# First FFN up product in the second unit, no zero-state work in the first block, no last-state work in the last block

### What does this kernel compute?

```python
def layer(x):                                  # x: 2 x 2048 x 512
    xn = layernorm(x)
    # Mamba2 branch, 16 heads of 64, state 128
    xb, z = split(xn @ in_proj_w.T)
    xb = silu(causal_conv4(xb) + conv_b)
    X, dt, B, C = split(xb @ x_proj_w.T)
    dt = softplus(dt @ dt_proj_w.T + dt_proj_b)
    Y = ssd(X * dt, -exp(A_log) * dt, B, C)    # the scan starts from a zero state;
    Y = (Y + X * D) * silu(z)                  # its final state is not returned
    attn = Y @ out_proj_w.T
    # FFN: every weight is quantised to -1, 0, 1 by the mean of its magnitudes
    hidden = sigmoid(xn @ q(w1).T) * (xn @ q(w2).T)
    return x + attn + hidden @ q(w3).T
```

### Which lines change?

- Blocks 1 to 7: `ffn_up(b, 0)` on TensorE goes from the end of unit 6 to unit 1, behind the state update. ScalarE's and VectorE's parts of it stay where they were.
- Block 0, units 0 to 3: the state is zero. The read of it (L581), its scaling on VectorE and GpSimd, and the state's decay are left out; the state is written, not added to; `scan` takes the skip term directly. The memsets of the states are gone.
- Block 7, units 4 to 7: the state update and all that feeds it is left out, as is the splitting of the state from unit 4 on.
- Signs: the order of `prep` is a little other (the third sum earlier), and the last two steps beside the FFN take one and three signs, not two and two. The last of them run behind `turned(b + 1)` and `hid_lo(b, kf - 1)` on VectorE.
- Last block: the down products of chunks 2 and 3 run one after the other, not interleaved.

```diff
+FEWER = {"off_mm": 4, "yoff": 4, "sd": 4, "y_skip": 4}
+BESIDE_FFN = [2, 2, 2, 2, 2, 2, 2, 1, 3]
 def at(block, name, n):
-    return block * PER[name] + n + 1
+    return block * PER[name] + n + 1 - FEWER.get(name, 0)
...
-    prep = list(kinds("O M O M O M O M  O M O M O M O M  M M M S M M M B  T M T M T M M M  T M T M T M T S "
-                      "M T M B T M M T  M T M T M M M M  M T S T B T " + "T T " * beside_ffn))
+    prep = list(kinds("O M O M O M O M  O M O M O M O M  M M M S M M M M  M B M T M T M T  M T M T M T S M "
+                      "M T M T B T M T  M T M T M M M M  S T T T T B T " + "T " * sum(BESIDE_FFN)))
...
+        def has_state(b, u):
+            return b > 0 or u >= FEWER["off_mm"]
+        def goes_on(b, u):
+            return b < nb - 1 or u < 4
...
 # TensorE
-            pe.wait_ge(S["cleared"], 9)
+            pe.wait_ge(S["cleared"], 3)
...
                 for u in range(len(units)):
-                    before_chunk(b, u)
+                    if has_state(b, u):
+                        before_chunk(b, u)
...
-                    update(b, u)
+                    if goes_on(b, u):
+                        update(b, u)
...
+                    if b and u == 1:
+                        ffn_up(b, 0)
                     if u + 2 < len(units):
                         project_z(b, u + 2)
-                    elif b and u == 6:
-                        ffn_up(b, 0)
...
-                for together in ((0,), (1,), (2, 3)):
+                for together in ((0,), (1,), (2, 3)) if b < nb - 1 else ((0,), (1,), (2,), (3,)):
                     ffn_down(b, together, between)
...
 # VectorE
             def add_state(b, u):
+                dve.wait_ge(S["st_mm"], at(b, "st_mm", u))
+                if not has_state(b, u):
+                    dve.tensor_scalar(st, banks[6][:], 1.0 / (B_SCALE * XE_SCALE), None,
+                                      ALU.mult).then_inc(S["state"], 1)
+                    return
...
             def scan(b, u):
-                dve.wait_ge(S["y_skip"], at(b, "y_skip", u))
+                if has_state(b, u):
+                    other = y_
+                    dve.wait_ge(S["y_skip"], at(b, "y_skip", u))
+                else:
+                    other = xs[u % 2]
+                    dve.wait_ge(S["skip"], at(b, "skip", u))
...
+                if b < nb - 1:
+                    turned(b + 1)
+                hid_lo(b, kf - 1)
                 if b == 0:
                     for kind, n in last:
                         prep_second(kind, n)
-                if b < nb - 1:
-                    turned(b + 1)
-                hid_lo(b, kf - 1)
...
 # GpSimd
-            for b in range(batches):
-                pool.memset(state[b][:], 0.0).then_inc(S["cleared"], 1)
-                for part in state_parts[b]:
-                    pool.memset(part[:], 0.0).then_inc(S["cleared"], 1)
...
-                    before_chunk(b, u)
+                    if has_state(b, u):
+                        if goes_on(b, u):
+                            before_chunk(b, u)
                     aside()
-                    scan(b, u)
+                    if has_state(b, u):
+                        scan(b, u)
```

More of the change, by code:

```diff
@@ L91, in mamba_ffn_block @@
     n_ff = 3 * pieces_per
-    beside_ffn = kf - 2
+    beside_ffn = len(BESIDE_FFN)
     units = [(c, hf) for c in (0, 2, 1, 3) for hf in range(halves)]
@@ L103, in kinds @@
             count[kind] += 1
-    prep = list(kinds("O M O M O M O M  O M O M O M O M  M M M S M M M B  T M T M T M M M  T M T M T M T S "
-                      "M T M B T M M T  M T M T M M M M  M T S T B T " + "T T " * beside_ffn))
+    prep = list(kinds("O M O M O M O M  O M O M O M O M  M M M S M M M M  M B M T M T M T  M T M T M T S M "
+                      "M T M T B M T M  M T M T M M M M  S T T T T B " + "T " * sum(BESIDE_FFN)))
     assert Counter(kind for kind, _ in prep) == {"mag": n_ff, "wout": ki, "sums": 3, "scales": 3, "tern": n_ff}
     in_units = sum(map(sum, BESIDE_UNIT))
-    assert in_units + 2 * beside_ffn == len(prep)
+    assert in_units + sum(BESIDE_FFN) == len(prep)
     loaded = [p for p in prep[:in_units] if p[0] in ("mag", "wout", "tern")]
@@ L251, in up_bank @@
             return banks[2 * ((m + 1) % 2) + j]
+        def has_state(b, u):
+            return b > 0 or u >= FEWER["off_mm"]
+        def goes_on(b, u):
+            return b < nb - 1 or u < 4
         def prep_cuts():
             left = list(prep)
-            for n in (*(n for unit in BESIDE_UNIT for n in unit), *[2] * beside_ffn):
+            for n in (*(n for unit in BESIDE_UNIT for n in unit), *BESIDE_FFN):
                 yield [left.pop(0) for _ in range(n)]
@@ L571, in before_chunk @@
                 bi = c // (chunks // batches)
-                if u:
+                if u and has_state(b, u - 1):
                     pe.wait_ge(S["yoff"], at(b, "yoff", u - 1))
@@ L883, in project_x @@
                     act.wait_ge(D[f"y_out{u % 2}"], rounds(b, u) * DMA)
+                elif u >= 2 and not has_state(b, u - 2):
+                    act.wait_ge(S["y_added"], at(b, "y_added", u - 2))
                 elif u >= 2:
@@ L907, in split_state @@
                 act.wait_ge(S["state"], at(b, "state", u))
-                act.wait_ge(S["off_mm"], at(b, "off_mm", u))
+                if has_state(b, u):
+                    act.wait_ge(S["off_mm"], at(b, "off_mm", u))
                 act.mul(state_parts[bi][0][:, cols], state[bi][:, cols], ST_SCALE).then_inc(S["st_hi"], 1)
@@ L960, in hid_hi @@
                 if m == 8:
-                    act.wait_ge(S["st_mm"], at(b, "st_mm", 7))
+                    act.wait_ge(S["st_mm"], at(b, "st_mm", 7 if goes_on(b, 7) else 3))
                 act.copy(hid[:, m, 0, :], full[m % 2][:]).then_inc(S["hid_hi"], 1)
@@ L1065, in scalar_program @@
                         project_x(b, u + 1)
-                        update(b, u + 1)
+                        if goes_on(b, u + 1):
+                            update(b, u + 1)
                     aside()
@@ L1071, in scalar_program @@
                         project_z(b, u + 2)
-                    split_state(b, u)
+                    if goes_on(b, u):
+                        split_state(b, u)
                 for m in range(kf):
@@ L1238, in project_x @@
                 dve.wait_ge(S["xs"], at(b, "xs", u))
-                if u:
+                if u and goes_on(b, u - 1):
                     dve.wait_ge(S["xe"], at(b, "xe", u - 1))
+                elif u:
+                    dve.wait_ge(S["xdt_hi"], at(b, "xdt_hi", u - 1))
                 dve.tensor_tensor(by_head(xdt[:], hd), by_head(xs[u % 2][:], hd),
@@ L1267, in add_state @@
                 st = state[c // (chunks // batches)][:, hf * half:(hf + 1) * half]
+                dve.wait_ge(S["st_mm"], at(b, "st_mm", u))
[3 more added lines that the diff above has]
+                    return
                 dve.wait_ge(S["sd"], at(b, "sd", u))
-                dve.wait_ge(S["st_mm"], at(b, "st_mm", u))
                 dve.scalar_tensor_tensor(out=st, in0=banks[6][:], scalar=1.0 / (B_SCALE * XE_SCALE),
@@ L1314, in scan @@
                 y_ = yac[u % 2]
-                dve.wait_ge(S["y_skip"], at(b, "y_skip", u))
+                if has_state(b, u):
[4 more added lines that the diff above has]
+                    dve.wait_ge(S["skip"], at(b, "skip", u))
+                    if u >= 2:
+                        dve.wait_ge(S["y_turned"], u - 1)
+                    else:
+                        dve.wait_ge(S["x_turned"], at(b, "x_turned", 3))
                 dve.wait_ge(S["diag_mm"], at(b, "diag_mm", 2 * u + 1))
                 dve.scalar_tensor_tensor(out=y_[:], in0=banks[4][:], scalar=1.0 / (M_SCALE * XDT_SCALE),
-                                         in1=y_[:], op0=ALU.mult, op1=ALU.add).then_inc(S["y_added"], 1)
+                                         in1=other[:], op0=ALU.mult, op1=ALU.add).then_inc(S["y_added"], 1)
                 dve.wait_ge(S["y_added"], at(b, "y_added", u))
@@ L1491, in vector_program @@
                         turn_y(b, u)
-                    add_state(b, u)
+                    if goes_on(b, u):
+                        add_state(b, u)
                     if u + 1 < len(units):
-                        update(b, u + 1)
+                        if goes_on(b, u + 1):
+                            update(b, u + 1)
                     if b == 0 and u and u % 2 == 0:
@@ L1563, in x_branch @@
                 else:
-                    pool.wait_ge(S["cleared"], 8)
+                    pool.wait_ge(S["cleared"], 2)
                 if b == 1 and m == 0:
@@ L1578, in project_x @@
                 pool.wait_ge(S["xdt"], at(b, "xdt", u))
-                if u:
-                    pool.wait_ge(S["xst_lo"], at(b, "xst_lo", u - 1))
-                else:
+                if u == 0:
                     pool.wait_ge(S["dst"], at(b, "dst", 0))
```

(9 more changed lines are left out.)

### What did one profiled run look like?

How to read it: one execution, slowest core, us unless ns; L and a number is a source line. 1 busy time by engine, 2 the same in 40 slices (tenths; PEclk the granted TensorE clock), 3 DMA queues, 4 the chain that set the end, 5 groups by cost and what they waited for, 6 DMA issues and landing times.

```text
span 1639.8 us, 25533 instructions
## 1 busy us (share of the span) xinstructions
PE 1574.9 (96%) x9206; PEld 757.0 (46%) x9206; DVE 1201.3 (73%) x1868; ACT 890.4 (54%) x1848; POOL 531.8 (32%) x502
## 2 busy tenths in 40 slices
PE   6788899999999999999999999999999999999999
PEld 3334444544444444444445444444444444444444
DVE  7877876698566985689746996569955698567972
ACT  6686526565356644466355663646535564456641
POOL 4246673243033421234121431314403243133320
PEclk9899899999999999999999999999999999999999
DMA  7154430142102330133201332023310233002420
GB/s 262 63 175 138 148 108 14 60 106 72 35 27 68 99 93 1 40 84 91 72 7 47 88 86 59 8 59 91 83 46 27 62 94 94 10 27 73 103 58 26
DMA packets 175613, 119.08 MB, mean 73 GB/s; under 512 B 125280, under 2 KB 127072, under 8 KB 175488
## 3 DMA queue, kind: packets, MB, share of 16 engines
q1 hardware_dynamic: 175488, 117.46, 25.3%
HBM read 94.09 MB, written 23.33 MB: 72 GB/s over the span
## 4 chain that ended last, share of the span: by engine, by line
PE 86%; issue 3%; DVE 2%; POOL 2%; ACT 2%; DMA 1%; DVEq 0%; POOLq 0%; SPq 0%; ACTq 0%
PE bank L564 18%; PE bank L674 17%; PE bank L692 9%; PE bank L474 9%; PE bank L647 9%; PE bank L458 9%; PE bank L484 4%; PE bank L596 3%; PE bank L608 2%; PE bank L581 2%; POOL less L1615 1%; PE bank L441 1%; ACT edc L923 1%; PE bank L631 1%; PE bank L496 0%
## 5 line engine op out<-in xcount | busy, mean ns | idle before, releaser
L564 PE MATMUL bank<-wx_hi,arena 128*128 128x512 f16 x1024 | 320.0, 383 | 0.0
L674 PE MATMUL bank<-xt_hi,q 128*128 128x512 f16 x704 | 267.8, 380 | 0.1
L674 PE MATMUL bank<-xt_lo,q 128*128 128x512 f16 x704 | 267.7, 380 | 0.0
L1583 POOL TENSOR_TENSOR xst<-xdt,dst 128x512 f32<-128x512 f32 x64 | 66.8, 1043 | 487.2 <-DVE xdt L1241 487.2
L564 PE MATMUL bank<-wx_lo,arena 128*128 128x512 f16 x512 | 196.1, 383 | 0.0
L692 PE MATMUL bank<-q,arena 128*128 128x512 fp8e4 x704 | 163.7, 381 | 0.0
L923 ACT ACTIVATE edc<-csl,csv 128x128 f32<-128x128 f32 x512 | 155.6, 387 | 0.8 <-DMA csl<-sums 0.8
L564 PEld LDWEIGHTS bank<-wx_hi,arena 128*128 128x128 f16 x1024 | 101.1, 99 | 115.1 <-issue 4.3
L1287 DVE TENSOR_TENSOR edc<-edc,gt 128x512 f32<-128x512 f32 x128 | 129.1, 1048 | 31.4 <-ACT edc L928 31.3
L1604 POOL TENSOR_TENSOR yac<-yac,xs 128x512 f32<-128x512 f32 x64 | 95.4, 1491 | 152.4 <-DVE yac L1308 152.4
L962 ACT CAST arena<-full 128x512 f16<-128x512 f32 x88 | 54.5, 619 | 148.0 <-DVE full L1354 148.0
(11 more groups left out here) (219 smaller groups left out, 3539.5 us busy)
## 6 DMA issues: line engine op xcount, KB each, us to landing
csl<-sums SPq DMA_DIRECT2D x128, 256.0 KB, 3.7
y_squares<-xs SPq DMA_DIRECT2D x56, 256.0 KB, 2.0
yac<-y_squares SPq DMA_DIRECT2D x168, 64.0 KB, 2.5
res<-x SPq DMA_DIRECT2D x32, 256.0 KB, 3.0
out<-res SPq DMA_DIRECT2D x32, 256.0 KB, 2.0
raw<-w_ffn SPq DMA_DIRECT2D x25, 256.0 KB, 2.9
full<-w_ffn SPq DMA_DIRECT2D x17, 256.0 KB, 4.2
yac<-x SPq DMA_DIRECT2D x16, 256.0 KB, 3.7
```

The lines of the kernel that those rows point to most:

```text
L564: i = pe.matmul(banks[0][:], act[:, k, c * P:(c + 1) * P], wt[:, k, hf * half:(hf + 1) * half], start=(n == 1), stop=(n == 3 * ki))
L674: i = pe.matmul(up_bank(m, j)[:], q12[:, j, m, k, :], part[:, k, :], start=(n == 1), stop=(n == 2 * kd))
L1583: pool.tensor_tensor(by_head(xst[:], hd), by_head(xdt[:], hd), heads_over(sml["dst"][:, c, :], hf * hph, hph, hd), ALU.mult).then_inc(S["x ...
```

### What were the times without the change?

| | |
|---|---|
| median of three runs | 1642.5 us (1642.33 to 1643.32) |
| the profiled execution | 1641.94 us, span 1639.8 us |
| granted TensorE clock, mean | 0.99 |
| TensorE (PE) busy | 1574.9 us, 96% |
| VectorE (DVE) busy | 1201.3 us, 73% |
| ScalarE (ACT) busy | 890.4 us, 54% |
| GpSimd (POOL) busy | 531.8 us, 32% |
| share of PE in the chain that ended last | 86% |

### What did the forecast say?

The prediction took TensorE, busy 1574.9 of 1639.8 us, to bound the kernel. Its terms, 12.7 + 2.6 + 5 + 0.6 = 20.9 us, took 1642.5 us to 1621.6 us, range 1615 to 1628 us.

### Faster or slower?

The kernel now needs 0.56% less time.

The changed kernel takes 1634.14 us (median of five runs, 1631.0 to 1634.81) against 1642.5 us: 0.9944 of the time before, 95% interval 0.9929 to 0.9958. That is 8.4 us, not 20.9 us.

A forecast was written before the change was run, and what follows sets the result against it.

The forecast's parts named there:

- TensorE sets the time, so only work taken off it or idle time closed counts.: Whole kernel: TensorE, busy 1574.9 of 1639.8 us, bounds the time; only its removed work or closed idle time counts.
- The 1.81 us should close: 7 x 1.81 = 12.7 us.: Third unit's diagonal product, seven later blocks: the moved first up product fills TensorE's 1.81 us wait, 12.7 us in all.
- Where the product left, no new wait should open.: Before the last unit's scan: the second up product (3.45 us) still stands there, so no new wait was expected.
- The forecast's way to slower: Third unit's idle time moves to last unit and FFN loop; signs delay second block some 6 us: 1648 us, chance 0.02.
- Four state updates in the last block, 2.6 us.: Last block: four state updates of 0.65 us each leave TensorE, all on the chain, 2.6 us.
- the third chunk's result no longer queues beside the fourth's: Kernel's end: the third chunk's result no longer queues with the fourth's; the pair takes 1.29 us, so 0.6 us goes.
- First block, 5 us: First block: zero-state reads (2.6 us) removed, scale waits (5.2 us) and next-input wait (3.6 us) shortened; together taken as 5 us.

### Why was the prediction wrong?

The main cause, shown: the first FFN up product fills TensorE's 1.81 us of idle time in the third unit of every later block, but VectorE's list of instructions takes as long as TensorE's for the units, so TensorE meets VectorE later in the block, at the seventh of its eight output projections, and waits there. Of the 12.7 us forecast for the move, about 2 us came, by the traces. With 0.5 us a unit taken off VectorE and nothing else changed, the kernel took 1621.5 us where the changed kernel took 1634.1 us, and each of the six middle blocks (the second to the seventh) 193.9 to 194.5 us where it took 195.3 to 196.4 us. With the same shortening but the first up product at its old place it took 1630.3 us, so neither makes the gain alone.

Point by point:

- "TensorE sets the time, so only work taken off it or idle time closed counts." It was read from the busy share of the whole span: TensorE 96%, VectorE 73%. Within the units VectorE was busy 57.88 of 62 us, and 3.5 us of the rest it waited for ScalarE's answer to its own result. Two engines were near the limit there, 12.35 us a unit on TensorE and 11.5 to 12.8 us on VectorE. In the Trainium skill, Perfetto Trace Analysis, section Optimization Strategy (Identifying Performance Opportunities), it is said that a kernel can have several regimes, with another most-contended engine in each; this trace agrees in part: VectorE's share rose from 73% over the span to 93% in the units, but TensorE stayed the busier of the two there (62.00 of 62 us).
- "The 1.81 us should close: 7 x 1.81 = 12.7 us." This step failed. The wait did close there, but a closed wait isn't a gain until TensorE has passed the next point where it needs the other engine. In the kernel before, TensorE came to the seventh output projection only 1.2 us (third block; 0.3 to 1.4 us over the seven) behind the end of the residual sum that frees its bank. Now it waits 0.9 to 2.3 us there, 9.1 us in all, and about 1.5 us more in the up products behind. The six middle blocks together gained 1.3 us where 10.9 us were forecast, the last one 0.8 us where 1.81 us were.
- "Where the product left, no new wait should open." It was followed to the last unit's diagonal product, and none opened there. That ended too early: the new wait is at the seventh output projection, which comes after it. Moving that projection 3.45 us later only sent the wait on to the up products (6.0 us for VectorE, 1.8 us of them in the first block, and 5.7 us for ScalarE), with the middle blocks at 1174.3 us together against 1174.1 us.
- The forecast's way to slower (the idle time moves to the last unit and the FFN, and the regrouped signs put off the second block) has this mechanism, idle time that moves to the FFN stage, but was priced at 1648 us with 6 us lost in the second block, which wasn't seen. A case in between, the move giving back most of its gain, should have carried the range up to 1635 us.
- "Four state updates in the last block, 2.6 us." Right: their TensorE time fell from 5.4 to 2.8 us. For the end, where the third chunk's result no longer queues beside the fourth's, 0.6 us were forecast, half of the pair's 1.29 us, and 0.25 us came (3.5 to 3.25 us from TensorE's last product to the end of the span): in the kernel before the third chunk's result had begun 0.4 us ahead of the end of that product. The last block as a whole gained 3.7 us: 2.6, 0.25 and 0.8 us of the move's 1.81 us.
- "First block, 5 us": 5.6 us in the profiled run. The work of the zero-state reads is 2.6 us (four times 0.65). TensorE's waits in that block fell only from 28.1 to 26.5 us: the scale waits went from 5.2 to 1.0 us and the wait for the next input from 3.6 to 2.3 us, but the first up product now waits 4.0 us in the middle, behind a third scale that VectorE reaches only after its signs. The rest, about 1.4 us, isn't taken apart, so that the term came near its 5 us is in part luck. (In the diff above the second line of the new `prep` is misprinted; the kernel has `"M T M T B M T M  M T M T M M M M  S T T T T B "` there.)

What stays open: the first block took 224.4, 226.2, 226.5, 227.0 and 230.0 us in five traces in which its program is the same, and 231.8 and 230.8 us in two with the old one. So by these traces its share of the gain lies anywhere from 0.8 to 7.4 us. That may be why the profiled run gained 10.6 us and the medians 8.4 us, and why the kernel with the seventh output projection put later read 3 us lower; what makes the first block vary wasn't tried. One thing that differs between these traces is TensorE's granted clock, which is at times at the lower of its two levels (1.2 and 2.4 GHz) in the first block, where TensorE also stands idle in waits: its mean over that block, as a share of the higher level, was 0.95 in the trace with 224.4 us, 0.94 in those with 226.5 and 227.0 us, and 0.93 in those with 226.2 and 230.0 us. In the units of a later block, where TensorE was busy 62.00 of 62 us, it was 1.00. It can't be the whole cause, since 226.2 and 230.0 us have the same mean.

### What carries over to other kernels?

Before a gap on the busiest engine is filled, take the busy time of each engine in that stage alone, and follow the other engines' lists to the next point where the busiest one needs them: the smallest slack on the way is the most that the filling can bring, unless the other engine gets earlier too. Two equal engines must be shortened together. Here the filled gaps gave about 2 us, a shorter VectorE list 2.5 us (3.2 us in the middle blocks), and both 11 to 12 us.

### What did the runs show of the hardware?

The same kind of VectorE instruction took up to twice as long beside GpSimd. The subtraction that makes a low part (128x512, f16 from f32) takes 0.69 us for the decay matrices, 0.97 us for the scaled x, which overlaps a GpSimd instruction in every unit, and 1.32 us for the state's input in 53 of 60 units (0.92 to 0.93 us in the other seven). The state's own low part took 0.7 us in all 55 cases in which no GpSimd instruction ran beside it; of the five in which one did, two took 0.93 and 0.99 us and three stayed at 0.68 to 0.69 us. So running beside GpSimd does not always cost time. GpSimd in the changed kernel at that point, columns as above:

```profile
572.93 1.04 POOL L1625 TENSOR_TENSOR xst<-xdt,dst 128x512 f32<-128x512 f32 x1 [3.95 <-DVE xdt L1264]
573.93 1.49 POOL L1628 TENSOR_TENSOR xs<-xs,dsk 128x512 f32<-128x512 f32 x1
575.39 1.04 POOL L1639 TENSOR_TENSOR state<-state,dec 128x512 f32<-128x512 f32 x1
```

VectorE's 1.32 us instruction began at 575.65, when GpSimd's at 575.39 was running until 576.43, and ended 0.54 us behind it. VectorE's instructions that read a PSUM bank kept to 0.65 to 0.68 us beside GpSimd (575.08, beside the one at 573.93). In the Trainium skill, SBUF — State Buffer, section Who interferes with whom, it is said that a VectorE instruction with two SBUF inputs contends with a GpSimd instruction that reads SBUF; this trace agrees, 1.32 against 0.69 us.

The collisions move with the schedule. With 0.5 us a unit taken off VectorE, its two decay products of the seventh unit fell mostly behind GpSimd's addition and took 1.39 us, not 2.35 us. Most of that came back as a wait: VectorE stood idle 1.11 us for ScalarE ahead of them, and its residual sum ended 2.3 us earlier in the third block.
